# Six neighbour products of the decay `a`: made by GpSimd one unit ahead, or by VectorE between the levels

## What was changed

VectorE no longer makes the products. GpSimd makes all six for unit `u-1` at the end of its own step `u`, after the scatter, one unit before VectorE uses them; for that there are two sets of product buffers. VectorE's `grow_q` waits for them by a new semaphore, and GpSimd waits, ahead of writing a set, until the levels of its last user are done.

```diff
+SIZES = (2, 4, 8, 16, 32, 64)
-        prod = {n: sb(f"prod{n}", [P, BU * LP // n]) for n in (2, 4, 8, 16, 32, 64)}
+        prod = [{n: sb(f"prod{i}_{n}", [P, BU * LP // n]) for n in (2, 4, 8, 16, 32, 64)} for i in range(2)]
...
             def body(u, par):
-                v_, z = u - 2, u - 4
-                vp, zp = par, par
+                w, v_, z = u - 1, u - 2, u - 4
+                wp, vp, zp = 1 - par, par, par
...
+                if live(w):
+
+                    need(pool, "a_ready", w + 1)
+                    need(pool, "grown", (w - 1) * LV)
+                    block = a[wp][:, :, :].rearrange("p b t -> p (b t)")
+                    for i, n in enumerate(SIZES):
+                        need(pool, "products", w * len(SIZES) + i)
+                        pairs = block.rearrange("p (n two) -> p n two", two=2)
+                        block = prod[wp][n][:, :]
+                        pool.tensor_tensor(block, pairs[:, :, 0], pairs[:, :, 1], ALU.mult).then_inc(s["products"], 1)
...
-                    block = af if size == 1 else prod[size][:, :]
+                    block = af if size == 1 else prod[vp][size][:, :]
...
-                def products(n, size):
-                    if not live(v_):
-                        return
-                    need(dve, "grown", v_ * LV + n)
-                    if size == 1:
-                        need(dve, "a_ready", v_ + 1)
-                    tl, tr = halves(af if size == 1 else prod[size][:, :], 1)
-                    tt(prod[2 * size][:, :], tl[:, :, 0], tr[:, :, 0], ALU.mult)
-
                 def grow_q(n, size):
...
+                    if size > 1:
+                        need(dve, "products", v_ * len(SIZES) + n)
+                    else:
+                        need(dve, "a_ready", v_ + 1)
...
-                products(0, 1)
...
-                products(1, 2)
...
-                products(2, 4)
...
-                products(3, 8)
...
-                products(4, 16)
...
-                products(5, 32)
```

More of the change, by code:

```diff
@@ L222, in bass_audio_tower_kernel @@
             q_mm k_mm a_mm v_mm q_ready k_ready a_ready v_ready
-            qs_ready lv1 lv2 lv4 lv8 lv16 lv32 lv64 lv128 diag_ready grown near_placed far_placed cross_placed
+            products qs_ready lv1 lv2 lv4 lv8 lv16 lv32 lv64 lv128 diag_ready grown near_placed far_placed cross_placed
             av den_ready rden_ready h3
```

## The computation

```python
q = jax.nn.relu(jnp.einsum('bsd,ed->bse', x_seq, Wq) + bq)
k = jax.nn.relu(jnp.einsum('bsd,ed->bse', x_seq, Wk) + bk)
v = jnp.einsum('bsd,ed->bse', x_seq, Wv) + bv
a = jax.nn.sigmoid(jnp.einsum('bsd,ed->bse', x_seq, Wa) + ba)
def step(carry, inp):
    s, z = carry
    q_t, k_t, v_t, a_t = inp
    s = a_t[:, :, None] * s + k_t[:, :, None] * v_t[:, None, :]
    z = a_t * z + k_t
    num = jnp.einsum('bi,bij->bj', q_t, s)
    den = jnp.sum(q_t * z, axis=-1, keepdims=True) + EPS
    return ((s, z), num / den)
```

## The kernel as it stood

| | |
|---|---|
| time, median of 3 runs | 587.65 us (586.44 to 588.78) |
| profiled execution, its own time | 589.72 us |
| its span in the trace | 587.9 us |
| VectorE (DVE) busy | 407.4 us, 69% |
| TensorE (PE) busy | 430.5 us, 73% |
| ScalarE (ACT) busy | 271.9 us, 46% |
| GpSimd (POOL) busy | 247.2 us, 42% |

### Profiler output for the unedited kernel

The page is one execution under the profiler, slowest core; times in us unless marked ns, Lnnn a source line. Parts: engine busy times, 40 slices in busy tenths (PEclk is TensorE's granted clock), DMA queues, the critical chain, the costliest instruction groups (busy, mean ns, idle before and its releaser), DMA issues.

```text
span 587.9 us, 14379 instructions
## 1 busy us (share of the span) xinstructions
PE 430.5 (73%) x5226; PEld 311.0 (53%) x5226; DVE 407.4 (69%) x1573; ACT 271.9 (46%) x617; POOL 247.2 (42%) x369
## 2 busy tenths in 40 slices
PE   1889999999997488878888888888874557545200
PEld 1666666656654156656666666666653437445100
DVE  6957676666765338999999999899988409535410
ACT  1222433324234277778788888788873323111000
POOL 4001011020040122345666566666444426777773
PEclk9989999999999679989999999999997679855555
DMA  5042121121210000011111111111000046111000
GB/s 176 18 161 89 45 89 47 51 84 46 66 42 1 9 11 11 13 44 45 45 39 40 39 37 38 31 39 31 26 25 25 22 128 221 44 39 34 11 20 1
DMA packets 26727, 29.15 MB, mean 50 GB/s; under 512 B 5287, under 2 KB 21269, under 8 KB 26400
## 3 DMA queue, kind: packets, MB, share of 16 engines
q1 hardware_dynamic: 21872, 23.37, 12.8%
q0 software_dynamic: 4352, 4.47, 2.9%
q10 hardware_dynamic: 432, 0.38, 0.2%
HBM read 15.06 MB, written 17.69 MB: 56 GB/s over the span
## 4 chain that ended last, share of the span: by engine, by line
PE 32%; DVE 27%; ACT 13%; POOL 13%; issue 12%; DMA 2%; DVEq 0%; POOLq 0%; SPq 0%
POOL out L467 11%; PE pair L509 4%; DVE k L1201 3%; PE pair L609 3%; PE pair L562 3%; PE pair L569 3%; ACT u3t L881 3%; DVE qs L1195 3%; DVE state L1140 3%; PE pair L581 2%; PE pair L651 2%; PE pair L661 2%; DVE ln_stats L1216 2%; PE pair L573 2%; DVE pay L1271 2%
## 5 line engine op out<-in xcount | busy, mean ns | idle before, releaser
L452 POOL DMA_INDIRECT slots<-pay,slot x64 | 67.2, 1050 | 22.3 <-issue 14.6
L395 POOL TENSOR_TENSOR qs<-xin 128x248 f32<-128x248 f32 x16 | 13.0, 814 | 136.2 <-DMA xin<-in_x 136.2
L467 POOL DMA_INDIRECT out<-res,u x56 | 54.9, 981 | 29.1 <-issue 16.8
L609 PEld LDWEIGHTS pair<-qs,k 128*32 128x32 f32 x2560 | 30.7, 114 | 52.6 <-DVE near L1212 40.3
L651 PE MATMUL pair<-u,wqka 128*128 128x470 f32 x96 | 51.1, 617 | 1.9 <-issue 1.0
L609 PE MATMUL pair<-qs,k 128*32 128x32 f32 x2560 | 40.1, 201 | 16.3 <-DVE near L1212 15.7
L407 POOL TENSOR_SCALAR h<-h,gbias 128x235 f32<-128x235 f32 x32 | 31.0, 970 | 34.9 <-DMA wsel<-in_we 34.9
L761 PE MATMUL pair<-wexp_c,ut 128*128 128x128 f32 x128 | 25.0, 357 | 26.9 <-DVE res L1388 26.9
L1388 DVE SCALAR_TENSOR_TENSOR res<-pair,u 128x128 f32<-128x128 f32 x56 | 15.8, 344 | 40.5 <-DMA out<-res,u 24.0
L1195 DVE TENSOR_TENSOR qs<-qs,prod 128x256 f32<-128x256 f32 x96 | 37.9, 395 | 7.5 <-PE pair L609 5.1
L420 POOL TENSOR_TENSOR h2c<-v,std 128x64 f32<-128x64 f32 x16 | 4.7, 292 | 88.3 <-DVE v L1367 77.3
(11 more groups left out here) (247 smaller groups left out, 1219.1 us busy)
## 6 DMA issues: line engine op xcount, KB each, us to landing
slots<-empty SPq DMA_DIRECT2D x12, 393.0 KB, 3.5
xin<-in_x SPq DMA_DIRECT2D x15, 248.0 KB, 2.8
u<-slots SPq DMA_DIRECT2D x14, 262.0 KB, 4.0
wsel<-in_we SPq DMA_DIRECT2D x32, 64.0 KB, 2.9
out<-plain SPq DMA_DIRECT2D x16, 128.0 KB
out<-plain SPq DMA_DIRECT2D x16, 107.0 KB
wexp<-in_wexp SPq DMA_DIRECT2D x1, 1024.0 KB, 4.8
bexp<-in_bexp SPq DMA_DIRECT2D x1, 1024.0 KB, 6.8
```

The source lines that it names most:

```text
L452: pool.indirect_dma_start(out=slots, out_offset=bass.IndirectOffsetOnAxis(ap=slot[zp][:, m:m + 1], axis=0), in_=pay[zp][:, m, :], in_offse ...
L467: pool.indirect_dma_start(out=out, out_offset=bass.IndirectOffsetOnAxis(ap=rows[e][:, m, P + 2:P + 3].bitcast(I32), axis=0), in_=res[e % R ...
L609: mm = pe.matmul(near_at(n, b)[32 * g:32 * g + 32, m * 32:m * 32 + 32], kk[:, at:at + 32], qq[:, at:at + 32], start=True, stop=True)
```

## Measured

New time over old: 1.0245, so slower.

The change makes the kernel slower: 602.29 us (600.8 to 602.88, four runs) against 587.75 us (586.44 to 588.78) of the kernel before in the same comparison. The ratio is 1.0245, with a 95% interval from 1.0217 to 1.0272. The profiled execution has a span of 600.3 us where it was 587.9.

What follows compares the result with a forecast made beforehand. VectorE was taken to set the second stage's pace, about 15 us a unit. A gain of 5 us (0.4 us over some 13 units), less 1 us for VectorE's slowing, was given as 583.3 us, range 577.5 to 588.0.

Steps and rivals of the forecast that it cites:

- the allowance for contention: VectorE beside GpSimd's products: some slowing of 0.05 to 0.1 us a unit, 1 us in all.
- the forecast gain of 0.4 us a unit: Second stage, VectorE without its six multiplies: about 0.4 us per unit over some 13 undisturbed units, 5 us.
- The reading of the adds: First stage, GpSimd's adds beside VectorE: it was GpSimd that grew longer, not VectorE.
- The 0.20 us between denominator and reciprocal: Without the second-largest product, the reciprocal starts at about 340.67 in place of 340.87, 0.20 us sooner.
- GpSimd has the room: GpSimd idles 3.0 us before h2c; six products should take about 2.3 us, wanted a few microseconds later.
- The largest product: Just ahead of VectorE's wait for TensorE's value product: its 0.33 us only lengthens the idle time of 0.40 us.
- The opposing case: Products beside VectorE's last two levels cost 0.1 us each, 0.6 a unit: about 590 us; slower by over 0.5%: 0.09.

## Review

### Why the prediction was wrong

The forecast was 583.3 us, faster; measured were 602.29 us against 587.75.

**The main cause.** GpSimd's multiplies, which read SBUF, run at the same time as VectorE instructions with two SBUF inputs, and some of those are held. In the kernel after, two such instructions of 64 elements, `r_scaled` and `r_logit`, rose from 223 and 217 ns to 448 and 458 ns. There and where both engines make the products, 36 of 42 instances of the two took 0.31 us or more: 32 of them ended 0.08 to 0.09 us after the end of one of GpSimd's multiplies, and four ended 0.47 us before the end of the first one. With nobody making the products the kernel took 584.96 us against 586.76 for the kernel before, and both instructions were back at 217 and 216 ns. With VectorE's own products put back and GpSimd's kept, it took 608.69 us; with GpSimd's six multiplies there replaced by fills of the same busy time, which read nothing, it took 587.06 us. The hold-up, with the fall of TensorE's clock, stands behind those 22 us. That it is the reads of SBUF that collide is the author's explanation: the runs agree with it, but the fills met those two instructions less often than the multiplies did, and no run shows the reads alone. Not every such instruction grew beside a multiply: `r_shifted`, with two SBUF inputs, took 0.21 to 0.25 us beside the products, where it took 0.22.

**The step that failed** was the allowance for contention. The prediction said that beside GpSimd's adds in the first stage it was GpSimd that grew longer, and allowed VectorE 0.05 to 0.1 us a unit, 1 us in all. In the kernel after, the stretch of a unit that VectorE sets, from the denominator to `ln_shift`, took 9.14 us; with nobody making the products it took 8.44. So the contention cost VectorE 0.70 us a unit, seven times the allowance or more, and the forecast gain of 0.4 us a unit there became a loss of 0.60 us (8.54 to 9.14 us). Where both engines make the products, it was on average 0.84 us on one instruction and 0.20 us on the next.

The reading of the adds was right, but they were a poor witness. Most VectorE instructions beside them read PSUM and one tensor of SBUF. The one that reads two tensors of SBUF had begun first, here 0.40 us ahead of the add; it kept its 0.70 us in all sixteen units. In the thirteen units in which the two met, the add ended 0.56 to 0.58 us after it, whether they began 0.32 or 0.56 us apart: the add was held, and took up to 0.95 us. Kernel before:

```profile
67.14 0.70 DVE L1146 SCALAR_TENSOR_TENSOR h<-u,cols,h 128x470 f32<-128x470 f32 x1
...
67.54 0.86 POOL L395 TENSOR_TENSOR qs<-xin 128x248 f32<-128x248 f32 x1 [8.81 <-DMA xin<-in_x]
```

So in the first stage the one that began first was not held. The recorded starts do not bear that out everywhere: where both engines make the products, `r_scaled` began 0.39 us ahead of the multiply's recorded start and was held; no run changes the order alone. A hint that VectorE can be held was at hand, later in the kernel before, where `qs` of level 1 began beside a scaling by GpSimd that was already running and took 0.62 us, against 0.41 us for `k` of the same size behind it, which met the end of that scaling:

```profile
353.73 0.90 POOL L407 TENSOR_SCALAR h<-h,gbias 128x235 f32<-128x235 f32 x1 [0.69 <-DMA wsel<-in_we]
...
353.85 0.62 DVE L1195 TENSOR_TENSOR qs<-qs,a 128x256 f32<-128x256 f32 x1
...
354.38 0.41 DVE L1201 TENSOR_TENSOR k<-k,a 128x256 f32<-128x256 f32 x1
```

**A second half was not foreseen at all:** TensorE's clock. The held-up instructions stand ahead of the merge that TensorE waits for before level 32. That wait was 0.3 us on average in the kernel before and 0.9 us in the kernel after, at most 1.55 us. In five of ten units the granted clock fell to 0.50, for 3.4 us in four of them and 6.8 us in one, 1.6 to 2.7 us after the end of that wait; in the kernel before it did so in one, for 3.4 us. There TensorE's work is on the way to the next denominator. That stretch went from 6.53 to 7.15 us on average. The fall is frequent where the hold-up is, and the hold-up does not decide it alone: with both engines making the products the fall stood in all ten units, with the products made by nobody or moved to another place in none; but the kernel before has it in one unit and the kernel with the fills in two, with the usual wait of 0.4 us, and five units of the kernel after kept the full clock. That TensorE's wait brings the fall about is the author's explanation, and no run varies the wait alone. In one unit of the kernel where both engines make the products, TensorE has no work from 377 to 378 us, and the clock is at 0.50 from 381 to 384 us.

**The gain was overrated too.** It was put at 5 us, 0.4 us a unit. With the products made by nobody the kernel took 584.96 us against 586.76, a gain of 2 us. From denominator to `ln_shift` it was 8.44 us in place of 8.54. The 0.20 us between denominator and reciprocal came, but TensorE's level 4 stands behind the gated expert's products and does not come sooner: from the denominator to the multiply behind it were 3.59 us in place of 3.66. The stretch was bounded by TensorE as nearly as by VectorE: without the products VectorE's busy time in a unit fell from about 14.2 to 13.6 us, and the unit itself only from about 14.9 to 14.8 us. The sum has a small slip as well: 5 us of gain and 1 us of allowance make 583.7 us, not 583.3.

**What held.** GpSimd has the room: its six products took 2.4 us, 2.3 were estimated, VectorE never waits for them, and GpSimd still idles for 1.0 to 3.4 us ahead of making `h2c`. The largest product was worth next to nothing: with the products made by nobody, the wait for the value product behind it grew from 0.4 to 0.6 us to 0.80 us in most units. The opposing case, 0.1 us on each product beside the last two levels, named the right kind of cost at about the right place. With about 590 us, some 2 us above the kernel before, it had a sixth of the 14.5 us that were lost: one hold-up was not 0.1 us but 0.1 to 0.9 us, and TensorE's clock was left out.

With the same six multiplies moved to just behind GpSimd's instruction for `h2c`, where VectorE mostly reads PSUM or waits for TensorE, the kernel took 584.13 us. So it was not the move to GpSimd that cost the time, but what stands beside it.

### What to carry to other kernels

Before moving work to GpSimd, list the VectorE instructions that will run beside it and mark those with two SBUF inputs: here such instructions were held by up to 0.9 us beside a GpSimd multiply of 0.64 us that reads SBUF. Try such work where VectorE reads PSUM, as `near` and `r_ranked` did here without loss (0.28 and 0.21 us), or where it waits for another engine; here that one choice was worth 17 to 18 us of 602. That VectorE kept its time beside one GpSimd instruction elsewhere is no price for the next pair: see what each of the two reads and which began first. When an engine is full but hands over to another at every step, ask how much sooner the other one can deliver before counting its relief as gain, and look at what its clock did where it had to wait: here, with a wait of 0.68 to 1.55 us ahead of level 32, it fell to 0.50 in 15 of 20 units, and with one of 0.26 to 0.44 us in 3 of 40.

### What the runs showed of the hardware

A 64-element VectorE instruction of 0.22 us with two SBUF inputs took up to 1.13 us beside one GpSimd multiply of 0.64 us, longer than that multiply itself. In one unit of the kernel where both engines make the products it began 0.39 us ahead of the recorded start of the multiply (376.33 and 376.72 us), and its end came 0.09 us after that of the multiply. So either the multiply held it from before its recorded start, or that record starts late; which of the two was not shown. With fills of the same busy time in place of the multiplies it took 225 ns on average, and 0.22 us in the three units where it ran beside one. Instructions with one input in PSUM kept their 0.28 and 0.21 us beside the largest product.

Where both engines made the products, VectorE's delay was 1 us a unit (9.61 us from denominator to `ln_shift`, 8.54 before). TensorE's granted clock fell to 0.50 for 3.4 us, 2.0 to 2.9 us after its wait ahead of level 32, and the way from `ln_shift` to the next denominator took 7.47 us where it had taken 6.53. What tips the clock is open: the kernel before has the fall in one unit of ten without a hold-up, and five units of the kernel after have the hold-up without the fall.
